# A two-layer graph kernel: the first product of adj with another way of turning its blocks, another load size and another number format on TensorE

**Trace summary.** One profiled execution on the slowest core, in us unless ns is written; L12 is line 12 of the kernel. 1 busy time (PEld: TensorE's weight loads), 2 busy tenths in 40 slices (PEclk: granted clock), 3 DMA queues, 4 the chain that ended last, 5 costly groups with the idle time before them and its releaser, 6 DMA issues.

```text
span 2934.8 us, 59319 instructions
## 1 busy us (share of the span) xinstructions
PE 2661.2 (91%) x21061; PEld 2411.9 (82%) x21061; DVE 2498.0 (85%) x3141; ACT 2019.8 (69%) x2115; POOL 568.1 (19%) x440
## 2 busy tenths in 40 slices
PE   6898989787989888869999999999999999999999
PEld 5677767676767666759999999999999999999998
DVE  6787878676878778789998999999999999999995
ACT  4555545454545545568888888888888888888885
POOL 0000000000000000013332233333223333322332
PEclk9999999899989999979999999999999999999999
DMA  9999999898999989944444444444444444444441
GB/s 242 234 245 227 240 209 249 202 226 204 252 227 232 236 198 240 239 164 179 179 173 165 157 163 176 178 172 171 176 161 161 170 179 178 172 170 165 167 165 72
DMA packets 367017, 566.14 MB, mean 193 GB/s; under 512 B 17424, under 2 KB 255120, under 8 KB 333968
## 3 DMA queue, kind: packets, MB, share of 16 engines
q1 hardware_dynamic: 358800, 541.19, 64.8%
q0 software_dynamic: 7936, 20.98, 2.2%
HBM read 553.72 MB, written 8.39 MB: 192 GB/s over the span
## 4 chain that ended last, share of the span: by engine, by line
PE 54%; issue 1%; ACT 0%; DVE 0%; POOL 0%; ACTq 0%; DVEq 0%; POOLq 0%
PE ps L921 32%; PE ps L911 12%; PE ps L912 6%; PE ps L909 4%; ACT pt L759 0%; DVE t L214 0%; DVE t L207 0%; DVE edge L806 0%; POOL o L743 0%; POOL out_x L746 0%; POOL rstd L740 0%; ACTq L180 0%; DVE y L836 0%; DVE st L841 0%; DVE shift L812 0%
## 5 line engine op out<-in xcount | busy, mean ns | idle before, releaser
L921 PE MATMUL ps<-Haug,pt 128*128 128x129 f32 x8192 | 1020.8, 277 | 23.3 <-ACT pt L759 23.3
L921 PEld LDWEIGHTS ps<-Haug,pt 128*128 128x128 f32 x8192 | 955.9, 191 | 30.9 <-ACT pt L759 26.4
L207 DVE SCALAR_TENSOR_TENSOR t<-r_wide,sr_cols,t 128x2048 f32<-128x2048 f32 x256 | 594.3, 2338 | 19.8 <-ACT t L201 10.0
L911 PE MATMUL ps<-ident,t 128*128 128x128 f32 x3072 | 569.0, 279 | 45.2 <-issue 31.4
L581 PE MATMUL ps<-ah,xh 128*128 128x512 f32 x1024 | 470.9, 460 | 93.3 <-DVE al L474 76.9
L388 ACT CAST ah<-ps 128x512 fp32r<-128x512 f32 x576 | 337.2, 586 | 313.6 <-PE ps L569 247.4
L912 PE MATMUL ps<-shift,edge 128*128 128x128 bf16 x3072 | 547.5, 220 | 0.0
L759 ACT ACTIVATE pt<-ps 128x1024 f32<-128x1024 f32 x384 | 393.7, 1025 | 187.4 <-PE ps L912 187.4
L201 ACT ACTIVATE t<-r_wide,leak_cols 128x2048 f32<-128x2048 f32 x256 | 512.4, 2003 | 1.1 <-PEq L221 1.1
L911 PEld LDWEIGHTS ps<-ident,t 128*128 128x128 f32 x3072 | 433.3, 141 | 81.2 <-issue 34.0
L214 DVE CUSTOM_DVE_ANT_0 t<-a_ring,t,high 128x2048 f32<-128x2048 f32 x192 | 450.1, 2344 | 11.1 <-DVE high L214 11.1
(11 more groups left out here) (73 smaller groups left out, 2402.5 us busy)
## 6 DMA issues: line engine op xcount, KB each, us to landing
a_ring<-in_adj SPq DMA_DIRECT2D x400, 1024.0 KB, 6.2
a_ring<-in_adj SPq DMA_DIRECT2D x448, 256.0 KB, 8.4
xg<-in_x POOLq DMA_DIRECT2D x16, 256.0 KB, 5.8
hg<-in_L_gnn_h POOLq DMA_DIRECT2D x16, 256.0 KB, 9.0
x_scratch<-x POOLq DMA_DIRECT2D x16, 256.0 KB, 8.1
x1r<-x_scratch POOLq DMA_DIRECT2D x64, 64.0 KB, 4.0
out_x<-o POOLq DMA_DIRECT2D x64, 64.0 KB, 3.8
Haug<-in_x SPq DMA_DIRECT2D x9, 256.0 KB, 6.6
```

What stands on the lines that cost most here:

```text
L207: dve.scalar_tensor_tensor(out=t[e][:, chunk(c)], in0=r_wide[:, chunk(c)], scalar=sr_cols[:, bass.ds(i, 1), 0], in1=t[e][:, chunk(c)], op0 ...
L911: pe.matmul(to, t[e][:, col:col + P], ident[:, :], is_transpose=True, start=True, stop=False)
L921: last = pe.matmul(ps[:, OUT + e, 0:HC], pt[:, q % 2, n * P:(n + 1) * P], Haug[:, blk, :], start=(blk == 0), stop=(blk == NB - 1))
```

**Starting point.**

| | before |
|---|---|
| median of three runs | 2940.88 us (2930.7 to 2945.61) |
| span of the profiled execution | 2934.8 us |
| its 16 groups, to the last product of stage 1 | about the first 1276 us |
| busy share: PE, DVE, ACT | 91%, 85%, 69% |

**Computes.**

```python
# x, h: 8192 x 128; adj: 8192 x 8192, all f32; W 128 x 128
def L0(x, adj, h):
    return 0.9 * (adj @ x) + 0.1 * h
def L1(X, A, W, b, a_s, a_r):
    H = X @ W.T + b
    s, r = H @ a_s, H @ a_r
    e = leaky_relu(A * s + A * r.T, 0.2)
    att = softmax(where(A > 0, e, -9e15), axis=1)
    return att @ H
x = layernorm(x + L0(x, adj, h))
x = layernorm(x + L1(x, adj, W, b, a_s, a_r))
```

**Change tried.** All 64 block columns are now turned by VectorE. A group's rows are taken in two halves of 256; a load is 256 rows by 4 x 1024 columns (4 MB, four DMAs of 1 MB, runs of 4 KB), each quarter of the partitions reading another quarter of adj's columns, and x is laid out to match. One VectorE instruction turns eight block columns (128x2048), and TensorE multiplies each by x in plain f32 with 256 moving columns. There are two slots of 4 MB and two buffers for turned blocks. The fp32r copies, their differences and TensorE's turns of adj are gone, and the product of a group alternates between two PSUM banks. The places of the per-group work are set anew among 16 steps. For stage 2, one of its two row buffers now lies in the second half of the ring.

```diff
+    HALF = 256
+    HM = HALF // Q
+    QW = N // QUARTERS
+    LW = 1024
+    LOADS = QW // LW
+    HALVES = BANK // HALF
+    OB = 8
+    OPL = LW // (OB * Q)
+    OPG = HALVES * OPH
+    SLOTS = 2
+    VT = 2
...
+    adj_squares = adj.rearrange("(g h m r) (q l w) -> g h l q r m w", h=HALVES, m=HM, r=Q, q=QUARTERS, w=LW)
+    x_squares = x.rearrange("(q k w) f -> q w k f", q=QUARTERS, w=Q)
...
+        t = [sb("t0", [P, N]), a_ring[:, CHUNKS * CW:2 * CHUNKS * CW]]
...
+            MIX_AT, TURN_AT, ADD_AT, STATS_AT, MEANS_AT = 0, 1, 2, 2, 3
+            X1T_AT, HEADS_AT, HEADM_AT, RTURN_AT = 7, 8, 9, 10
...
+                            wait(sp, v_turned, op_before(g, (n - SLOTS + 1) * OPL))
+                            for q in range(QUARTERS):
+                                sp.dma_start(square_slot[q * Q:(q + 1) * Q, slot], adj_squares[g, s, l, q])\
+                                    .then_inc(slot_in[slot], 16)
...
-                def lo(g, k):
-                    dve.wait_ge(hi_done, g * NB + k + 1)
-                    whole = ps[:, nth[k] % TURN_BANKS] if kinds[k] == "T" else vt[:, nth[k] % 2]
-                    dve.tensor_tensor(al[:, buf(k)], whole, ah[:, buf(k)], ALU.subtract).then_inc(lo_done, 1)
+                def turn_squares(g, o):
+
+                    n, u = o // OPL, o % OPL
+                    slot = n % SLOTS
+                    if u == 0:
+                        dve.wait_ge(slot_in[slot], 16 * QUARTERS * (g * (LPG // SLOTS) + n // SLOTS + 1))
+
+                    wait(dve, multiplied, op_before(g, o - VT + 1))
+                    w = u * OB * Q
+                    dve.transpose(vt[:, o % VT].rearrange("p b (m r) -> p b m r", r=Q),
+                                  square_slot[:, slot, :, w:w + OB * Q].rearrange("p m (b r) -> p b m r", r=Q))\
+                        .then_inc(v_turned, 1)
...
-                    pe.matmul(ps[:, PROD], xh[:, cols], ah[:, buf(k)], start=(k == 0), stop=False)
-                    pe.matmul(ps[:, PROD], xl[:, cols], ah[:, buf(k)], start=False, stop=False)
-                    pe.matmul(ps[:, PROD], xh[:, cols], al[:, buf(k)], start=False, stop=(k == NB - 1))\
-                        .then_inc(multiplied, 1)
+                def multiply(g, o, odd):
+                    s, l, u = o // OPH, o // OPL % LOADS, o % OPL
+                    if o == 0:
+
+                        wait(pe, prod_moved, g - 1)
+                    if isinstance(g, int) and g == 0 and s == 0:
+                        pe.wait_ge(x_in[l * OPL + u], 16 * QUARTERS)
+                    pe.wait_ge(v_turned, op_before(g, o + 1))
+                    for n in range(OB):
+                        blk = (l * OPL + u) * OB + n
+                        last = pe.matmul(ps[:, odd, s * HALF:(s + 1) * HALF], x_sq[:, blk, :], vt[:, o % VT, n, :],
+                                         start=(blk == 0), stop=(blk == NB - 1))
+                    last.then_inc(multiplied, 1)
```

More of the change, by code:

```diff
@@ L47, in gnn_kernel @@
     GROUPS = N // BANK
[L48 to L71, removed]
-    Q = 32
+    Q = 32
+    QUARTERS = P // Q
+    HALF = 256
[6 more added lines that the diff above has]
+    OPL = LW // (OB * Q)
+    OPH = LOADS * OPL
+    OPG = HALVES * OPH
+    SLOTS = 2
+    LPG = HALVES * LOADS
+    assert LPG % SLOTS == 0 and OPL * OB * Q == LW
+    VT = 2
+    XPIECES = NB // OB
     assert GROUPS % 2 == 0
@@ L92, in gnn_kernel @@
     scratch = nc.dram_tensor("x1_scratch", (N, F), F32, kind="Internal").ap()
-    adj_groups = adj.rearrange("(g a p) j -> g p a j", a=SUB, p=P)
     adj_tiles = adj.rearrange("(t p) j -> t p j", p=P)
-    adj_squares = adj.rearrange("(g m r) (l q w) -> g l q r m w", m=BANK // Q, r=Q, q=P // Q, w=P)
-    x_squares = x.rearrange("(l q s r) f -> l q r s f", q=P // Q, s=JW // P, r=Q)
+    adj_squares = adj.rearrange("(g h m r) (q l w) -> g h l q r m w", h=HALVES, m=HM, r=Q, q=QUARTERS, w=LW)
+    x_squares = x.rearrange("(q k w) f -> q w k f", q=QUARTERS, w=Q)
     x_groups = x.rearrange("(g a p) f -> g p a f", a=SUB, p=P)
@@ L122, in gnn_kernel @@
         Haug = sb("Haug", [P, NB, HC])
-        a_ring = sb("a_ring", [P, RING * SUB * JW])
-        square_slot = a_ring[:, :].rearrange("p (s m w) -> p s m w", s=RING, m=BANK // Q)
+        a_ring = sb("a_ring", [P, SLOTS * HM * LW])
+        square_slot = a_ring[:, :].rearrange("p (s m w) -> p s m w", s=SLOTS, m=HM)
         with ExitStack() as place:
-            xh = sb("xh", [P, N], F32R, place)
-        t = [sb("t0", [P, N])]
+            x_sq = sb("x_sq", [P, NB, F], F32, place)
+        t = [sb("t0", [P, N]), a_ring[:, CHUNKS * CW:2 * CHUNKS * CW]]
         high = sb("high", [P, 2, CHUNKS])
-        load_slot = a_ring[:, :].rearrange("p (s a j) -> p s a j", s=RING, a=SUB)
-        chunk_slot = a_ring[:, 0:RING * CW].rearrange("p (s j) -> p s j", s=RING)
-        x_raw = Haug[:, :, :].rearrange("p b c -> p (b c)")[:, 0:N]
+        chunk_slot = a_ring[:, 0:CHUNKS * CW].rearrange("p (s j) -> p s j", s=CHUNKS)
         const_in = sem("const_in")
@@ L140, in gnn_kernel @@
         const_done = sem("const_done")
-        slot_in = [sem(f"slot_in{i}") for i in range(RING)]
-        chunk_in = [sem(f"chunk_in{i}") for i in range(RING)]
+        slot_in = [sem(f"slot_in{i}") for i in range(SLOTS)]
+        chunk_in = [sem(f"chunk_in{i}") for i in range(CHUNKS)]
         wt_turned = sem("wt_turned")
@@ L145, in gnn_kernel @@
         weights_done = sem("weights_done")
-        xh_done = sem("xh_done")
-        xl_done = sem("xl_done")
-        turned = sem("turned")
         v_turned = sem("v_turned")
-        hi_done = sem("hi_done")
-        lo_done = sem("lo_done")
         multiplied = sem("multiplied")
@@ L226, in gnn_kernel @@
             bias_wide = sb("bias_wide", [P, D + 2], F32, L0)
[L227 to L230, removed]
+            vt = sb("vt", [P, VT, OB, HALF], F32, L0)
             xg = sb("xg", [P, BANK], F32, L0)
@@ L244, in gnn_kernel @@
             off0 = sb("off0", [P, SUB], F32, L0)
-            PROD, M0, M1, M2 = range(TURN_BANKS, TURN_BANKS + 4)
+            M0, M1, M2 = 5, 6, 7
             PER = SUB // 2
             heads_ps = ps[:, M0:M0 + 2, 0:PER * (D + 2)].rearrange("p b (a c) -> p b a c", a=PER)
[L251 to L266, removed]
+            MIX_AT, TURN_AT, ADD_AT, STATS_AT, MEANS_AT = 0, 1, 2, 2, 3
+            X1T_AT, HEADS_AT, HEADM_AT, RTURN_AT = 7, 8, 9, 10
+            WEIGHTS_AT = 3
             def groups(eng, group):
@@ L274, in groups, with op_before @@
                 group(GROUPS - 1, GROUPS - 2, 1)
-            WEIGHTS_AT = NB // 4
+            def op_before(g, o):
+                return g * OPG + o
             block = L0.enter_context(nc.Block())
@@ L281, in _ @@
             def _(sp):
-                xv = x.rearrange("(b p) f -> p b f", p=P)
                 def weights():
@@ L290, in x_piece @@
                 def x_piece(i):
[L292 to L297, removed]
-                def loads(g, before, odd):
[L300 to L305, removed]
+                    for q in range(QUARTERS):
+                        sp.dma_start(x_sq[q * Q:(q + 1) * Q, i * OB:(i + 1) * OB, :],
+                                     x_squares[q, :, i * OB:(i + 1) * OB, :]).then_inc(x_in[i], 16)
@@ new lines, in loads @@
+                def loads(g, before, odd):
+                    for s in range(HALVES):
+                        for l in range(LOADS):
+                            n = s * LOADS + l
+                            slot = n % SLOTS
+                            wait(sp, v_turned, op_before(g, (n - SLOTS + 1) * OPL))
+                            for q in range(QUARTERS):
+                                sp.dma_start(square_slot[q * Q:(q + 1) * Q, slot], adj_squares[g, s, l, q])\
+                                    .then_inc(slot_in[slot], 16)
+                            if before is None and s == 0:
+                                for i in range(l * OPL, (l + 1) * OPL):
@@ L306, in loads @@
                                     x_piece(i)
-                                    met.append(i)
-                            if len(met) == 3:
+                            if before is None and n == 1:
                                 weights()
[L310 to L321, removed]
@@ L322, in _ @@
-                groups(sp, loads)
[L324 to L328, removed]
+                groups(sp, loads)
+                for c in range(CHUNKS):
+                    sp.wait_ge(v_turned, GROUPS * OPG - OPL)
                     sp.dma_start(chunk_slot[:, c], adj_tiles[0, :, c * CW:(c + 1) * CW]).then_inc(chunk_in[c], 16)
@@ L367, in _ @@
             def _(act):
[L368 to L374, removed]
                 def weights():
@@ L380, in weights, with move @@
                     act.copy(bias_wide[:, :], ps[:, M1, 0:D + 2]).then_inc(weights_done, 1)
[L382 to L394, removed]
+                def move(g, odd):
+                    act.wait_ge(multiplied, op_before(g + 1, 0))
```

(119 more changed lines are left out.)

**After the run.** The kernel now needs 2.7% more time.

The changed kernel takes 3019.02 us (median of four runs, 3012.96 to 3020.95) against 2935.79 us before: a ratio of 1.0269 (95% interval 1.0218 to 1.0319). It is slower, and outside the range that was predicted.

The account below looks back on a forecast made before the run. The prediction took TensorE to bind stage 1 (about 935 us) once loads sped up; with hiccups and start, 1010 to 1030 us, plus stage 2's unchanged 1634, saving about 255. It predicted 2685 us, 8 times in 10 between 2625 and 2765.

Parts of the forecast that it names:

- The bound at first: Stage 1 of the kernel before: DMA engines bind it, busy 97% of the time at only 228 GB/s.
- the cause of that low rate: Stage 1's loads: short packets from 512-byte runs hold 228 GB/s; 4 KB runs give about 340 GB/s, 790 us.
- The rest of the sum: TensorE's products about 935 us, hiccups, first load and x: stage 1 at 1010 to 1030 us; stage 2 keeps 1634.
- hiccups: Stage 1: VectorE's per-group work stands between its turns with only two buffers, estimated at 3 us a group.
- the start: Beginning of stage 1: the first load and x, 15 to 30 us.
- the 1276 us: Time the prediction gave stage 1 of the kernel before, out of 2934.8 us.
- its saving: Whole kernel: about 255 us saved, from a shorter stage 1 with stage 2 unchanged.
- The road to slower: Stage 1: 4 MB loads await a whole free slot, no faster than 228 GB/s, no overlap; about 2960 us; slower 0.03.

**Why the prediction was wrong.**

**The main cause.** The change sends all of adj, 268 MB, through loads that write 32 partitions each; before, 28 of 64 block columns (117 MB) came that way, and the rest in loads over all 128. Such loads, one after the other in one queue, keep the 16 DMA engines full at 215 GB/s (a packet takes 296 ns on average), and 268 MB at 215 GB/s are 1249 us of a stage 1 of 1347 us. When each load read the same pieces and wrote them over all 128 partitions (the product is then that of a permuted adj), the packet took 159 ns, the rate was 297 GB/s at a share of 0.77, and the kernel took 2645.73 instead of 3019.02 us. Spread over 64 partitions, 0 to 63 or 64 to 127, it stayed at 219 GB/s and 3000.45 us. With every load as in the change, but those to partitions 64 to 127 issued from a second queue, the kernel took 2778.35 us.

The Trainium skill states the rule for 32 and for 64 partitions on its page SBUF — State Buffer, section "Door 1: The DMA port swizzle": partitions 0 to 31 and 0 to 63 both reach 8 of 16 ports, with about 218 GB/s at best. The traces agree within a few GB/s, with 215 to 217 over 32 partitions and 219 over 64, all queues counted.

**The bound at first: right.** The prediction said that the DMA engines bind stage 1 of the kernel before (share 0.97 at 228 GB/s). With only VectorE's narrow loads spread over 128 partitions that kernel fell from 2941 to 2783.54 us, so the loads did bind.

**The step that failed: the cause of that low rate.** It put the 228 GB/s down to the short packets, and so took runs of 4 KB to come at about 340 GB/s, by scaling with the number of packets between stage 1's 228 and stage 2's 369 GB/s. But stage 2's loads are not only longer in their runs, they write 128 partitions; the two effects were read as one. With its 512-byte runs kept and only their writes spread, the kernel before rose from 224 to 258 GB/s between 300 and 900 us; with runs eight times as long on 32 partitions the change got 215 to 217. The trace of the kernel before had it already: between 620 and 624 us, where 1763 of 1771 packets are short ones to 32 partitions, it shows 223 GB/s. So on 32 partitions the longer run gave nothing. The transfer of adj, put at 790 us, takes 1249 at the measured 215 GB/s, and so the DMA engines kept the bound that was to pass to TensorE.

**The rest of the sum came close.** With the writes spread over 128 partitions TensorE binds, as forecast. Two lines of VectorE's turns in that run (start us, us, and in brackets the idle time before):

```profile
524.68 2.31 DVE L382 STREAM_TRANSPOSE vt<-a_ring 128x2048 f32<-128x2048 f32 x1 [1.14 <-PE ps L471]
528.13 2.31 DVE L382 STREAM_TRANSPOSE vt<-a_ring 128x2048 f32<-128x2048 f32 x1 [1.14 <-PE ps L471]
```

VectorE turns eight block columns in 2.31 us and then waits 1.14 us for TensorE: a step is 3.45 us, where 3.65 was forecast, and 256 of them are 883 us, where the prediction had 935. Stage 1 took 973 us with these loads (1010 to 1030 forecast) and stage 2 1639 (1634 forecast), so the predicted 2685 us was within 40 us of a kernel whose loads don't bind. In part the errors cancel: 973 less 883 leaves 90 us outside of the steps, where the prediction named 48 us of hiccups and 15 to 30 for the start. Its own terms add up to 998 to 1013, not 1010 to 1030, and the 1276 us from which it took its saving end some 18 us behind the last product.

**The road to slower that it named.** It gave 2960 us, if the 4 MB loads ran no faster than 228 GB/s and did not overlap the turns. The rate was the right worry, the mechanism not: a share of 1.02 leaves no gap between loads, so the wait for a whole free slot cost nothing that shows. The chance of 0.03 that it gave to slower rested on the one explanation of the 228 GB/s.

**What the change is worth without its loads.** With loads over 128 partitions on both sides the kernel before takes 2783.54 us and the changed one 2645.73, each with the product of a permuted adj. The rest of the change (the turns by VectorE, the plain f32 product, the longer runs and larger loads, not told apart) so gains 138 us; the narrow loads cost 373 us in the changed kernel and 158 in the one before.

**What to carry to other kernels.**

A full DMA share doesn't say what fills it. Divide the time of the packets by their number to get the mean time of one, and compare loads that differ in one thing only: length of the run, pieces read, partitions written. Before a layout sends more bytes through loads to a part of the partitions, look for the rate that the present kernel gets on such loads alone: here, in stretches of a few us, 223 GB/s on 32 partitions. If the layout needs quarters, issue quarters of both halves from two queues: that alone took the changed kernel from 3019.02 to 2778.35 us, with the same data in the same places.

**What was not expected of the hardware.**

A packet to SBUF, of about 4 KB in all but a few, took 296 ns on average in loads of 32 partitions and 159 ns in loads of 128. On 32 partitions runs of 512 bytes and of 4 KB moved alike, at 223 and 217 GB/s. Loads of 32 partitions each, to 0 to 63 from one queue and to 64 to 127 from another, reached 265 GB/s where one queue had 217, a gain of 22%, and 366 GB/s in a stretch of 11 us in which both queues ran. The Trainium skill's page SBUF — State Buffer, section "Can I just issue two DMAs to hit both halves?", gives 6% for two concurrent DMAs; here the measurement differs, with a queue of 1 MB loads on either side, and it decides.
